# Eight Q/K projection groups of a head pair: four PSUM banks, and a wait on the evacuation of four groups ago

### What is the reference?

```python
xn = layernorm(x)
q, k, v = heads(xn @ Wq), heads(xn @ Wk), heads(xn @ Wv)      # 16 heads of 64
scores = einsum('bnqd,bnkd->bnqk', q, k) + position_bias(rel_emb)
hidden = einsum('bnqk,bnkd->bnqd', softmax(scores), v)
x = x + merge_heads(hidden) @ Wo
h = gelu(quant_act(layernorm(x)) @ quant_weight(w1).T)
return x + quant_act(h) @ quant_weight(w2).T
```

### Which lines change?

The eight groups of a head pair are numbered 0 to 7 and use banks 0, 1, 2, 3, 0, 1, 2, 3. TensorE no longer waits after each group for its copy. Before group 4 to 7 it waits for the copy of the group that used the same bank, four groups earlier, and after group 7 it waits for the last copy. The matmuls, the copies and their order on each engine are the same.

```diff
                 r.wait("tensor", "dS", wlk)
+                qkg = {}
                 for wi, dstp in ((0, qTp), (1, kTp)):
                     for tg in range(4):
-                        bk = tg % 2
+                        gidx = 4 * wi + tg
+                        bk = gidx % 4
+                        if gidx - 4 in qkg:
+                            r.wait("tensor", "S", qkg[gidx - 4])
                         h_, tv = tinc()
...
                         E("scalar", lambda S, dstp=dstp, tg=tg, bk=bk: S.copy(
                             dstp[:, 512 * tg:512 * (tg + 1)], ps[bk]))
                         sc = r.inc("scalar", "S")
-                        r.wait("tensor", "S", sc)
+                        qkg[gidx] = sc
+                r.wait("tensor", "S", sc)
 
                 r.wait("sync", "T", r.val("T"))
```

### What did one profiled run look like?

How to read it: one execution, slowest core, us unless ns; L and a number is a source line. 1 busy time by engine, 2 the same in 40 slices (tenths; PEclk the granted TensorE clock), 3 DMA queues, 4 the chain that set the end, 5 groups by cost and what they waited for, 6 DMA issues and landing times.

```text
span 8972.6 us, 46513 instructions; the slowest of 8 cores (8958.8 to 8972.6 us)
## 1 busy us (share of the span) xinstructions
PE 3172.1 (35%) x12444; PEld 1032.2 (12%) x12444; DVE 2123.8 (24%) x2353; ACT 2025.4 (23%) x2198; POOL 85.1 (1%) x164
## 2 busy tenths in 40 slices
PE   0000036767763000333155037767763000333155
PEld 0000011212211000111022011111211000111022
DVE  0343300000001363466300300000001363466300
ACT  0001104654640000122100105545640000122100
POOL 0000000000000000000000000000000000000000
PEclk9999988988986555666577578888986555666577
DMA  3443121000012302100222230000012302100222
GB/s 67 139 142 101 63 60 36 15 17 26 15 31 84 92 28 54 32 24 24 55 75 74 64 63 24 15 19 24 15 33 82 93 25 54 35 24 24 52 75 75
DMA packets 659524, 459.46 MB, mean 51 GB/s; under 512 B 545986, under 2 KB 578884, under 8 KB 651076
## 3 DMA queue, kind: packets, MB, share of 16 engines
q1 hardware_dynamic: 650564, 447.81, 17.0%
q0 software_dynamic: 8704, 8.66, 0.7%
HBM read 209.23 MB, written 143.79 MB: 39 GB/s over the span
## 4 chain that ended last, share of the span: by engine, by line
DMA 20%; DVE 19%; ACT 18%; PE 17%; SPq 12%; issue 7%; DVEq 5%; ACTq 1%; PEldq 0%; PEld 0%; POOL 0%; POOLq 0%
ACT AR L731 10%; SPq L103 10%; PE PS L982 5%; DMA ARF<-w_in 4%; DVEq L280 3%; PE PS L668 3%; DVE qst_b L294 3%; DVE qst_u L302 2%; DVE qst_c L289 2%; SPq L106 2%; ACT qst_t L945 2%; DVE AR L316 2%; ACT AR L914 2%; DVE stc_mcol L921 2%; PE PS L712 2%
## 5 line engine op out<-in xcount | busy, mean ns | idle before, releaser
L908 PE MATMUL PS<-AR 128*128 128x512 bf16 x2016 | 508.7, 420 | 2420.9 <-DMA AR<-xq_dram 1546.9
L731 ACT ACTIVATE AR<-PS,neg40c 128x1024 bf16<-128x1024 f32 x1024 | 1141.0, 1114 | 381.5 <-issue 198.9
L982 PE MATMUL PS<-AR 128*128 128x512 bf16 x1984 | 458.1, 391 | 726.4 <-DMA AR<-hq_dram 665.7
L781 DVE RECIPROCAL ARF<-ARF 128x32 f32<-128x32 f32 x16 | 5.6, 353 | 2779.5 <-DMA ARF<-ARF 2779.5
L908 PEld LDWEIGHTS PS<-AR 128*128 128x128 bf16 x2016 | 211.5, 106 | 2718.8 <-issue 2527.8
L616 PE MATMUL PS<-AR 128*128 128x512 bf16 x448 | 133.4, 448 | 917.9 <-DMA AR<-wv_bf 853.4
L712 PE MATMUL PS<-AR 64*128 64x512 bf16 x1024 | 406.9, 397 | 123.5 <-DMA AR<-g_dram 123.5
L742 PE MATMUL PS<-AR 128*65 128x512 bf16 x1024 | 387.7, 379 | 166.7 <-ACTq L92 166.5
L720 PE MATMUL PS<-AR,j_sb 128*128 128x512 bf16 x1024 | 409.0, 399 | 0.0
L716 PE MATMUL PS<-AR 64*128 64x512 bf16 x1024 | 407.3, 398 | 0.0
L724 PE MATMUL PS<-AR,j_sb 128*128 128x512 bf16 x1024 | 398.8, 389 | 0.0
(11 more groups left out here) (111 smaller groups left out, 3316.4 us busy)
## 6 DMA issues: line engine op xcount, KB each, us to landing
ARF<-w_in SPq DMA_DIRECT2D x64, 512.0 KB
ARF<-w_in SPq DMA_DIRECT2D x32, 1024.0 KB
xtile<-x_in SPq DMA_DIRECT2D x64, 512.0 KB
hq_dram<-AR SPq DMA_DIRECT2D x32, 1024.0 KB
AR<-g_dram SPq DMA_DIRECT2D x32, 992.0 KB
x_dram<-x1t SPq DMA_DIRECT2D x32, 512.0 KB
xtile<-x_dram SPq DMA_DIRECT2D x32, 512.0 KB
xtile<-x_dram SPq DMA_DIRECT2D x64, 256.0 KB
```

The lines of the kernel that those rows point to most:

```text
L731: E("scalar", lambda S, ewg=ewg, j=j: S.activation(out=ewg[:, 0:1024], in_=PS[:, 1024 * j:1024 * (j + 1)], func=AF.Exp, bias=neg40c[:], sc ...
L908: E("tensor", lambda T, tt=tt, dc=dc, hg=hg: T.matmul(ps[hg], xqT[dc][:, 128 * tt:128 * (tt + 1)], w1qT[dc][:, 512 * hg:512 * (hg + 1)], s ...
L982: T.matmul(ps[bk], hqT[hc][:, 128 * ttl:128 * (ttl + 1)], w2qT[hc][:, 512 * dg:512 * (dg + 1)], start=(hc == 0), stop=False))
```

### How long did it take before?

| what | value |
|---|---|
| time, median of 2 runs | 8990.69 us (8988.16 to 8993.22) |
| profiled execution: its own time | 8974.18 us |
| profiled execution: span of its slowest core (core 1) | 8972.6 us |
| PE busy | 3172.1 us (35%) |
| DVE busy | 2123.8 us (24%) |
| ACT busy | 2025.4 us (23%) |
| matmuls of the Q/K projections (L668, L674) | 896 and 128 records |
| L668 in the chain that ended last | 3% of the span |
| mean granted TensorE clock of the cores | 0.747 to 0.749 of full speed |

### What was predicted before the run?

The prediction took the Q/K projections to be bound by a chain through TensorE and ScalarE in turn. Removing 119 us of gaps, less 6 us for the clock, saves 113 us: 8878 us, range 8845 to 8915.

### Did it help?

The edit saved 1.4% of the run time.

| what | before | with the change |
|---|---|---|
| median time | 8986.01 us (8979.02 to 9006.19, 6 runs) | 8863.67 us (8853.25 to 8876.18, 7 runs) |
| profiled execution: its own time | 8974.18 us | 8843.7 us |
| profiled execution: span of its slowest core | 8972.6 us | 8842.2 us (core 5) |
| PE / DVE / ACT busy | 3172.1 / 2123.8 / 2025.4 us | 3151.4 / 2123.9 / 2023.8 us |
| mean granted TensorE clock of the cores | 0.747 to 0.749 | 0.744 to 0.747 |

The ratio of the times is 0.9859, with a 95% interval of 0.9847 to 0.9872. The medians differ by 122.3 us.

The account below looks back on a forecast made before the run.

Parts of the forecast that it names:

- The gap and its count: Q/K projections: 2.77 us round less eight matmuls at 0.214 us each leaves 1.06 us per group, 112 times, 119 us removed.
- Nothing takes it back: Q/K projections: copy of 0.59 us plus signalling fits inside a 1.71 us group; last copy exposed only beside longer bias load.
- The clock: the term with the wrong sign: First groups of each head pair: half-speed work gives back 8 us, the clock might rise earlier; 6 us taken off.
- The first part: Gaps ahead of the clock's rise, filled at half speed, give back about half: some 0.5 us per head pair, 8 us.
- The second part: In the projections, denser work might raise the clock earlier; with this, 6 us was taken off instead of 8.
- The feared fall of the clock: Unbroken projection keeps the groups at the lower clock level, 3.43 us each: 70 us slower, 9060 us; held unlikely.

### Why was the prediction right, and where its size was off?

The main cause of the 1.4% is that TensorE no longer stands still, after each of the first seven projection groups of a head pair, for the end of the eighth matmul, a ScalarE copy of 0.59 us and the signals around it. Before, the profile showed 112 such waits of 0.89 us of idle, and a group every 2.77 us; with the change it shows none, and a group every 1.72 us. The seven gaps per head pair make 7.63 us less, 122.1 us in the 16 head pairs, out of 122.3 measured. In a second series of runs, four banks with the old wait took 9019.17 us against 9011.98 for the kernel before, ratio 1.001; two banks with the wait moved to the copy of two groups ago took 8882.02 us, ratio 0.9856, the same as the change's 0.9859. So the place of the wait is the cause, not the number of banks.

**The gap and its count.** The forecast took 1.06 us per gap, as 2.77 us per round less eight matmuls at 0.214 us, times 112. From the fourth group on, where the clock is at its higher level in both kernels, the mean rounds, from the start of a group to the start of the next, differ by 1.05 to 1.06 us. With one wait put back after the seventh group alone, that round took 1.16 us more, of which 0.11 us is a second wait that stands there. The price was right, and 118.7 us of the 122.1 are this term (118.2 at the measured price). The Trainium skill, "TensorE: Matmul & The Clock Gate", section "Wait — 56ns, not 53.3ns?", gives 215.7 ns from start to start for 512 columns at 2.4 GHz; this trace agrees, with 1.51 us for seven, 0.216 us each.

**Nothing takes it back.** The forecast said that a copy of 0.59 us and its signals fit inside a group, so the wait on an earlier copy never holds. That held even with two banks and a wait on the copy of two groups ago: TensorE has no wait on ScalarE left before a projection group there. It also said that the last copy hides beside the bias load, and the time from the last projection matmul to the first score matmul stayed the same, 7.4 to 7.8 us before and 7.3 to 7.9 after.

**The clock: the term with the wrong sign.** The forecast put 8 us against the gain, because work that moves ahead of the rise of the clock runs at half speed, and took off 6 of them, because denser work might also raise the clock earlier. The first part came out about as said. With the change the clock usually rises inside the second group, whose round takes 2.12 us on average against 1.73 us at the higher level; 16 times 0.39 us are 6 us. The second part was far too small. In the kernel before, the second group ran wholly at the lower level (3.15 us for seven matmuls) in 41 of 128 head pairs (16 on each of 8 cores), and the third too in 10 of them. This lengthened the second and third rounds from 2.78 us to 3.31 and 2.89 us on average, 0.6 us per head pair or 10 us in all, and it is gone with the change, where the second group ran so in 2 of 128 and the third in none. Together the clock gave about 4 us, or 122.1 - 118.7 = 3.4 us over the plain sum of the gaps, where the forecast had 6 us less. That difference of 9 us is what the forecast of a 113 us gain missed; the other 5 us between 8878 and 8863.67 are the time before, forecast from 8990.69 and measured as 8986.01 with more runs.

That the moment of the rise moved stands in the traces too. Counted from the first matmul of a head pair, the granted clock rose before the change after 2.4 to 4.3 us in 89 of 128 head pairs, after 7.5 to 8.7 us in 29 and after 12.4 to 12.8 us in 10. With the change it rose after 2.6 to 5.8 us in all of them. With only the wait after the first group put back, a pause of TensorE from about 3.6 to 4.5 us, it rose after 2.6 to 4.3 us in 60 and after 7.4 to 9.4 us in 68 (25 of 64 on the four cores with the higher mean clock in that run). This shows the cause: an early pause of TensorE can put off the rise. The Trainium skill says of this clock, in "TensorE: Matmul & The Clock Gate", section "What's actually happening", that "the default state is throttled, and activity releases the throttle"; the counts agree in direction.

**The feared fall of the clock.** The strongest way to a slower kernel was that unbroken work keeps the groups at the lower level, at 3.43 us each. It did not happen: the granted clock rose within 5.8 us in all 128 head pairs and never fell before the last projection matmul. Between 1685.00 and 1697.60 us in the span of one core it was 0.97 of full speed while PE was busy all the time.

What stays open is why the clock rises after 3 us in one head pair and after 5 us in the next of the same kernel. With the change 45 of 128 rises came later than 4.3 us, about as many as the 39 that came late before; that a pause puts off just these is likely and not shown.

### What carries over to other kernels?

When the chain alternates between a producer and a short consumer, and the profile shows the same idle note at every group, price it as the round less the producer's own start-to-start time, and multiply by the count of waits; here that gave 119 of 122 us, where the idle notes alone (0.89 us each, 99.8 us) fall short. Moving the wait one group back (the buffers were there: two banks already took turns) was all it took; by the same reckoning more buffers should help only where the consumer takes longer than the groups of lookahead, which no run here tested. A pause before TensorE's clock has risen can cost more than itself (here 1.04 us in its own round and on average 0.68 us in the next two, 0.47 on the four cores with the higher granted clock), so the first groups are the ones to keep unbroken.

### What did the runs show of the hardware that was not expected?

- One gap of about 1 us after the first group left the second group wholly at the lower clock level in 69 of 128 head pairs (26 of 64 on cores 0 to 3), against 2 of 128 without a gap, and no rise of the granted clock came between 4.3 and 7.4 us after the first matmul, where 45 of 128 came between 4.3 and 5.8 us without it. Before the change, once the clock had risen, repeated gaps of 0.89 us with 1.9 us of work between them never brought it down: the granted clock did not fall inside any of the 128 projections.
- A second wait of TensorE on a semaphore value that had long been reached cost about 0.1 us where it stood in an exposed gap: 0.99 against 0.89 us of idle, 2.88 against 2.77 us per round with a wait after every group and four banks, and 1.00 us of idle with the one wait after the seventh group. With the change the same kind of wait stands before groups five to eight, and costs nothing that shows: 1.72 to 1.73 us from start to start with it, the same as without it.
